# A graph network in two stages: the order of the prologue around its first convolutions

## The diff under test

GpSimd's first `power` does the small groups ahead of the large one, and DVE's calls follow that order. The fused weights of layers 2, 3 and 4 are multiplied behind the convolutions of chunk 0; ScalarE keeps an extra float32 copy of each (`kept`, in the memory of `s2`), and DVE forms the low halves from it in windows 3, 4 and 5. Idle transposes are added or enlarged in three places. The transfer of W2 is issued behind the second clearing of `ac`, and DVE normalises the fusion weights before it copies the small groups' second supports. Other lines follow from these.

```diff
--- before.py
+++ after.py
@@ -200,6 +200,7 @@
         wl = zg[:].rearrange("p o (l d) -> p (o l) d", d=D)[:, 0:LAYERS, :]
         wlt = cg[:].rearrange("p o (l d) -> p (o l) d", d=D)[:, 0:LAYERS, :]
         wit = ng[:, 0, 0:GATES]
+        kept = s2[:].rearrange("p (l q) d -> p l (q d)", l=3)
 
         st1, ag1 = sb("st1", [128, SLOTS, SB, 6]), sb("ag1", [128, SLOTS, SB, 2])
         rs1, nm1 = sb("rs1", [128, SLOTS, SB]), sb("nm1", [128, SLOTS, SB])
@@ -210,7 +211,7 @@
         PR, PH, PZ, PI, PT, PG, PL, PM = P
 
 
-        WF_BANKS = (3, 4, 6, 7, 3)
+        WF_BANKS = (3, 4, 6, 0, 3)
 
         ALONE = dict(adj=(P[0], P[2]), y=(P[5], P[4]), ha=(P[0], P[2]), hb=(P[5], P[3]), s=(P[4], P[1], P[0]),
                      o=(P[2], P[5]))
@@ -232,8 +233,8 @@
         ac_in = [sem(f"ac{c}_in") for c in range(CHUNKS)]
         ac_act_in = sem("ac_act_in")
         ac_pool_in = [sem(f"ac{c}_pool_in") for c in range(2)]
-        wit_ok, wlt_ok, table_ok, sub_ok, f0_ps, x0_ok, a0_ok = map(sem, (
-            "wit_ok", "wlt_ok", "table_ok", "sub_ok", "f0_ps", "x0_ok", "a0_ok"))
+        wit_ok, wlt_ok, table_ok, sub_ok, f0_ps, x0_ok, a0_ok, kept_ok = map(sem, (
+            "wit_ok", "wlt_ok", "table_ok", "sub_ok", "f0_ps", "x0_ok", "a0_ok", "kept_ok"))
         ident_ok, ac_zero, dve_c, pool_c, exp_ok = map(sem, ("ident_ok", "ac_zero", "dve_c", "pool_c", "exp_ok"))
         prep_t, prep_a, prep_f, prep_hi, prep_lo, fw_ok, b_ok = map(sem, (
             "prep_t", "prep_a", "prep_f", "prep_hi", "prep_lo", "fw_ok", "b_ok"))
@@ -313,8 +314,8 @@
             load_adj_rows(sp, 0, SP_ADJ, ac_in[0])
             load_x_rows(sp, 0, TA, xta_in)
             load_x_rows(sp, 0, XT_SP, xt_in)
+            sp.wait_ge(ac_zero, 2)
             sp.dma_start(w2[:], W2.rearrange("g (c h) d -> h g c d", c=HC)).then_inc(w2_in, 16)
-            sp.wait_ge(ac_zero, 2)
             load_adj_rows(sp, 1, SP_ADJ1, ac_in[1])
             for h in range(2):
                 load_half(sp, xn, x, h * CB // 2, x0_in[h])
@@ -370,7 +371,7 @@
             def power(c):
 
                 pool.wait_ge(deg_ok, c + 1)
-                for some in (slice(0, len(TA)), slice(len(TA), NT)) if c == 0 else (slice(0, NT),):
+                for some in (slice(len(TA), NT), slice(0, len(TA))) if c == 0 else (slice(0, NT),):
                     nc.gpsimd.tensor_tensor(dinv[:, c, some], safe[:, some], minus_half[:, some], ALU.pow).then_inc(pow_ok, 1)
 
             def spread(c):
@@ -503,6 +504,8 @@
 
                 act.wait_ge(prep_f, l + 1)
                 nc.scalar.copy(wf[:, l, 0, :], P[WF_BANKS[l]][:, 0:GATES]).then_inc(prep_hi, 1)
+                if l >= 2:
+                    nc.scalar.copy(kept[:, l - 2, :], P[WF_BANKS[l]][:, 0:GATES]).then_inc(kept_ok, 1)
 
             def adjacency(c):
 
@@ -535,6 +538,8 @@
             def second_a(c):
 
                 act.wait_ge(s_ps, 3 * c + 1)
+                if c == 1:
+                    act.wait_ge(prep_lo, 6)
                 nc.scalar.copy(s2[0:ROWS[0], 0:4, :],
                                banks(c)["s"][0][0:ROWS[0], :].rearrange("p (t d) -> p t d", t=4)).then_inc(sa_ok, 1)
 
@@ -589,8 +594,6 @@
             high_weights(1)
             load_rows(NG * HC + NG, b_ih.rearrange("(c h) -> c h", h=128))
             load_rows(NG * HC + NG + 3, b_hh.rearrange("(c h) -> c h", h=128))
-            high_weights(2)
-            high_weights(3)
             adjacency(0)
             neighbours(0)
             act.wait_ge(prep_t, 4)
@@ -604,6 +607,8 @@
             act.wait_ge(b_ok, 1)
             output_a(0)
             output_b(0)
+            high_weights(2)
+            high_weights(3)
             high_weights(4)
             nc.scalar.copy(maskc[:], P[3][:, GATES:GATES + B]).then_inc(prep_a, 1)
 
@@ -742,7 +747,7 @@
             def scaled_part(tiles):
 
                 part_ = slice(tiles[0], tiles[-1] + 1)
-                dve.wait_ge(pow_ok, 1 if tiles is TA else 2)
+                dve.wait_ge(pow_ok, 1 if tiles is TB else 2)
                 dve.wait_ge(prep_c, 4)
                 link(TT(dinv[:, 0, part_], dinv[:, 0, part_], zero[:, part_], ALU.mult))
                 if tiles is TB:
@@ -838,8 +843,14 @@
 
             def low_weights(l):
 
-                dve.wait_ge(prep_hi, l + 1 if l < 4 else l + 2)
-                TT(wf[:, l, 1, :], P[WF_BANKS[l]][:, 0:GATES], wf[:, l, 0, :], ALU.subtract).then_inc(prep_lo, 1)
+                if l < 2:
+                    dve.wait_ge(prep_hi, l + 1)
+                    product = P[WF_BANKS[l]][:, 0:GATES]
+                else:
+                    dve.wait_ge(prep_hi, l + 2)
+                    dve.wait_ge(kept_ok, l - 1)
+                    product = kept[:, l - 2, :]
+                TT(wf[:, l, 1, :], product, wf[:, l, 0, :], ALU.subtract).then_inc(prep_lo, 1)
 
             def half_norm1(visit, some):
 
@@ -890,25 +901,20 @@
                 last.then_inc(ln2_st, 1)
 
             degrees(0)
+            scaled_part(TB)
             low_weights(0)
             scaled_part(TA)
-            spread(0)
-            spread(1)
-            scaled_part(TB)
-            spread(2)
-            spread(3)
+            for t in TA:
+                spread(t)
             low_weights(1)
             adjacency(0)
             neighbours(0)
-            dve.wait_ge(prep_hi, 5)
+            dve.wait_ge(prep_hi, 3)
             TT(wh[:, 1, :], P[1][:, 0:GATES], wh[:, 0, :], ALU.subtract).then_inc(prep_lo, 1)
             dve.wait_ge(fw_in, 16)
             link(nc.vector.tensor_reduce(fmx[:], fw[:], AX.X, ALU.max, negate=True))
             TS(fw[:], fw[:], fmx[:], None, ALU.add).then_inc(sub_ok, 1)
             hidden_b0(0)
-            low_weights(2)
-            second_b1(0)
-            second_b2(0)
             dve.wait_ge(exp_ok, 1)
             link(nc.vector.reduce_sum(fsum[:], fw[:], AX.X))
             link(nc.vector.reciprocal(fsum[:], fsum[:]))
@@ -916,7 +922,8 @@
             dve.wait_ge(prep_a, 1)
             TT(gb[:], biasc[:, BI:BI + 2], biasc[:, BI + 3:BI + 5], ALU.add)
             TT(fb2[:], biasc[:, NG * HC:BI], fw[:], ALU.mult).then_inc(b_ok, 1)
-            low_weights(3)
+            second_b1(0)
+            second_b2(0)
             gather(0)
             ones(0)
             add_visit(0)
@@ -928,7 +935,6 @@
             add_visit(3)
             lo_state(0, PL)
             dve.wait_ge(prep_a, 2)
-            low_weights(4)
             lo_neighbours(0, PG)
             norm1(2)
             ones(1)
@@ -986,6 +992,8 @@
                     lo_neighbours(k + 2, PG)
                 if w.sg + 2 < CHUNKS and w.i == Plan.SCALED:
                     scaled(w.sg + 2)
+                if k in (3, 4, 5):
+                    low_weights(k - 1)
             final = B // SB - 1
             norm2(final - 3)
             leave(final - 1, PT)
@@ -1024,7 +1032,6 @@
 
                 pe.wait_ge(bda_ok, 1)
                 turn_adjacency(0, 0)
-                stay_warm(8, P[5])
                 pe.wait_ge(bdb_ok, 1)
                 turn_adjacency(0, 4)
                 turn_adjacency(0, 5)
@@ -1148,6 +1155,7 @@
             for i in range(3):
                 last = TR(P[0][:, i * 128:(i + 1) * 128], wir[:, i, :], ident[:])
             last.then_inc(prep_t, 1)
+            stay_warm(8, P[5])
             pe.wait_ge(wl_in, 16)
             for l in range(4):
                 TR(P[2][:, l * 128:(l + 1) * 128], wl[:, l, :], ident[:])
@@ -1158,10 +1166,11 @@
             last.then_inc(prep_t, 1)
             pe.wait_ge(wit_ok, 1)
             pe.wait_ge(wlt_ok, 1)
-            for l in range(4):
-                fused_weights(l)
-            stay_warm(6, P[5])
+            fused_weights(0)
+            fused_weights(1)
+            stay_warm(16, P[5])
             first_adjacency()
+            stay_warm(4, P[5])
             neighbours(0)
             nr = NG * HC + NG + 6
             pe.wait_ge(w_in, 16 * 4)
@@ -1179,14 +1188,15 @@
             output_b(0)
             pe.wait_ge(mask_in, 16)
             TR(P[3][:, GATES:GATES + B], maskr[:], ident[0:B, 0:B])
+            fused_weights(2)
+            fused_weights(3)
             fused_weights(4)
-            stay_warm(8, P[4])
             pe.wait_ge(gathered, ADDS)
             for visit in range(SLOTS):
                 back_visit(visit)
-            stay_warm(18, PR)
+            stay_warm(18, PG)
             for _ in range(12):
-                MM(PR[:, 0:128], wh[:, 0, 0:128], wh[:, 0, 128:256], start=True, stop=True)
+                MM(PG[:, 0:128], wh[:, 0, 0:128], wh[:, 0, 128:256], start=True, stop=True)
 
             def turn(bank, src):
                 for q in range(SB):
@@ -1219,6 +1229,7 @@
                     pe.wait_ge(ln1_dve, 1)
                 turn(bank, entering(visit)).then_inc(X_ps, 1)
 
+            pe.wait_ge(kept_ok, 1)
             enter(0, PL)
             pe.wait_ge(a0_ok, 1)
             aggregate(0, PG, entering(0))
@@ -1227,8 +1238,11 @@
```

(4 more changed lines are left out.)

## The computation

```python
def _L0_gnn_ref(x, adj, W1, b1, W2, b2, fusion_w):     # only nodes 0 to 24 of each graph
    norm_w = jax.nn.softmax(fusion_w)
    fused = jnp.zeros_like(x)
    for g, idx_list in enumerate(GROUPS):              # five groups of 25, 9, 7, 6 and 6 nodes
        idx = jnp.asarray(idx_list)
        x_g = x[:, idx, :]
        adj_g = adj[:, idx][:, :, idx]
        h = _graph_conv(x_g, adj_g, W1[g], b1[g])      # 128 -> 256, relu
        out_g = _graph_conv(h, adj_g, W2[g], b2[g])    # 256 -> 128, relu
        fused = fused.at[:, idx, :].add(norm_w[g] * out_g)
    return fused

def _graph_conv(x, adj, W, b):
    n = adj.shape[-1]
    A = adj + jnp.eye(n, dtype=adj.dtype)
    deg = jnp.sum(A, axis=-1)
    deg_safe = jnp.where(deg == 0, 1.0, deg)
    dinv = jnp.where(deg == 0, 0.0, deg_safe ** (-0.5))
    norm_adj = dinv[:, :, None] * A * dinv[:, None, :]
    support = jnp.einsum('bnd,de->bne', x, W)
    out = jnp.einsum('bnm,bme->bne', norm_adj, support) + b
    return jax.nn.relu(out)

def _L1_gnn_ref(x, adj, mask, weight, w_ih, w_hh, b_ih, b_hh):
    A = (adj != 0).astype(x.dtype)
    h = x
    for l in range(weight.shape[0]):                   # five layers
        m = jnp.einsum('bnd,de->bne', h, weight[l])
        agg = jnp.einsum('bij,bid->bjd', A, m)
        h = _gru_cell(agg, h, w_ih, w_hh, b_ih, b_hh)
    return h * mask[..., None]

x = _layernorm(x + _L0_gnn_ref(x, adj, ...), axis=-1)
x = _layernorm(x + _L1_gnn_ref(x, adj, nodemask, ...), axis=-1)
```

## The kernel as it stood

| | before |
|---|---|
| median of 3 runs | 537.79 us (537.71 to 539.58) |
| the profiled execution, its time and its span | 539.44 us, 537.2 us |
| mean granted TensorE clock | 0.985 |
| TensorE matmul busy | 516.6 us (96%) |
| DVE busy | 435.4 us (81%) |
| ScalarE busy | 368.5 us (69%) |
| GpSimd busy | 250.9 us (47%) |
| TensorE's share of the chain that ended last | 89% |

### Its profile

One profiled execution on the slowest core, in us unless ns is written; L12 is line 12 of the kernel. 1 busy time (PEld: TensorE's weight loads), 2 busy tenths in 40 slices (PEclk: granted clock), 3 DMA queues, 4 the chain that ended last, 5 costly groups with the idle time before them and its releaser, 6 DMA issues.

```text
span 537.2 us, 8518 instructions
## 1 busy us (share of the span) xinstructions
PE 516.6 (96%) x2991; PEld 442.1 (82%) x2991; DVE 435.4 (81%) x965; ACT 368.5 (69%) x681; POOL 250.9 (47%) x301
## 2 busy tenths in 40 slices
PE   7999999999999999999999999999999999999970
PEld 5888889888888889888888888888888888888850
DVE  4489765899979877889989986688988989778785
ACT  2448665767866676787785666687776678777644
POOL 6658513458532354457633243445552254423235
PEclk8999999999999999999999999999999999999995
DMA  5767610000000000000000000000000001000002
GB/s 143 185 181 201 162 33 5 1 1 0 2 1 0 6 27 21 21 20 21 1 1 1 1 0 22 21 20 21 0 2 1 1 1 35 25 21 0 1 0 79
DMA packets 35563, 17.29 MB, mean 32 GB/s; under 512 B 4305, under 2 KB 35482, under 8 KB 35522
## 3 DMA queue, kind: packets, MB, share of 16 engines
q1 hardware_dynamic: 32489, 15.12, 10.7%
q10 hardware_dynamic: 2393, 1.41, 1.0%
q0 software_dynamic: 640, 0.22, 0.3%
HBM read 12.54 MB, written 4.19 MB: 31 GB/s over the span
## 4 chain that ended last, share of the span: by engine, by line
PE 89%; DVE 4%; ACT 2%; POOL 1%; DMA 1%; issue 1%; ACTq 1%; POOLq 0%; DVEq 0%
PE p L1206 20%; PE p L1208 20%; PE p L1207 19%; PE p L1200 13%; PE p L1193 8%; PE p L1086 3%; PE p L1060 2%; PE p L1079 1%; PE p L1069 1%; PE p L1004 1%; DMA zg<-in_L_gnn_weight_dram 1%; PE p L1124 1%; DVE st L885 1%; DVE cg L969 1%; POOL rs L432 1%
## 5 line engine op out<-in xcount | busy, mean ns | idle before, releaser
L470 POOL TENSOR_TENSOR dg<-hT,ng 128x512 f32<-128x512 f32 x80 | 126.4, 1579 | 257.8 <-ACT ng L677 257.8
L1206 PE MATMUL p<-ghi,wf 128*128 128x512 f32 x240 | 101.1, 421 | 0.0
L1206 PE MATMUL p<-hhi,wh 128*128 128x512 f32 x237 | 99.7, 421 | 0.0
L1208 PE MATMUL p<-ghi,wf 128*128 128x512 f32 x240 | 94.4, 394 | 0.0
L1207 PE MATMUL p<-glo,wf 128*128 128x512 f32 x240 | 93.6, 390 | 0.0
L1208 PE MATMUL p<-hhi,wh 128*128 128x512 f32 x237 | 93.2, 393 | 0.0
L1207 PE MATMUL p<-hlo,wh 128*128 128x512 f32 x237 | 92.5, 390 | 0.0
L969 DVE SCALAR_TENSOR_TENSOR cg<-p,biasc,rg 128x512 f32<-128x512 f32 x80 | 59.8, 748 | 38.2 <-ACT rg L659 37.2
L659 ACT ACTIVATE rg<-p,gb 128x512 f32<-128x512 f32 x80 | 55.4, 692 | 34.4 <-PE p L1208 28.6
L677 ACT ACTIVATE ng<-cg,biasc 128x512 f32<-128x512 f32 x80 | 57.9, 723 | 22.9 <-DVE cg L972 22.6
L1200 PEld LDWEIGHTS p<-an,nat 128*128 128x128 f32 x512 | 66.9, 191 | 5.1
(11 more groups left out here) (147 smaller groups left out, 852.4 us busy)
## 6 DMA issues: line engine op xcount, KB each, us to landing
xn<-in_x_dram SPq DMA_DIRECT2D x8, 512.0 KB, 4.7
an<-in_adj_dram SPq DMA_DIRECT2D x8, 512.0 KB, 7.5
out_dram<-xn SPq DMA_DIRECT2D x16, 256.0 KB, 2.3
xt<-in_x_dram SPq DMA_DIRECT2D x16, 50.0 KB
w<-in_L_gnn_W_dram ACTq DMA_DIRECT2D x1, 640.0 KB, 4.8
w<-in_L_gnn_W_dram SPq DMA_DIRECT2D x1, 640.0 KB, 5.4
zg<-in_L_gnn_weight_dram ACTq DMA_DIRECT2D x1, 320.0 KB, 4.1
xt<-in_x_dram SPq DMA_DIRECT2D x8, 36.0 KB
```

What stands on the lines that cost most here:

```text
L470: nc.gpsimd.tensor_tensor(dg[:, w.k % 2, :], hT[:, w.slot, :], ng[:, w.k % 2, :], ALU.subtract).then_inc(d_ok, 1)
L1206: MM(bank[:], w[:, 0, cols], xhi, start=start, stop=False)
L1208: return MM(bank[:], w[:, 1, cols], xhi, start=False, stop=stop)
```

## Measured

New time over old: 0.9968, so close to no change.

| | before | after |
|---|---|---|
| median, 22 runs each | 539.26 us (537.71 to 540.84) | 537.51 us (536.90 to 538.95) |
| ratio after to before | | 0.9968, 95% interval 0.9958 to 0.9978 |
| profiled execution, time and span | 539.44 us, 537.2 us | 537.83 us, 535.8 us |
| mean granted TensorE clock | 0.985 | 0.987 |
| scaling of the adjacency starts | 16.43 us | 14.85 us |

The kernel is faster by 0.32%, about 1.7 us. The time is all made ahead of the first adjacency: from the start of the scaling to the first recurrent product it takes 37.85 - 16.43 = 21.42 us before and 36.29 - 14.85 = 21.44 us after.

The account below looks back on a forecast made before the run. The prediction took TensorE to bound the kernel from about 38 us on, so only an earlier start or interruptions count. Its terms, -1.2 to -2.1, -0.1 and +0.3, were summed to about -1.6 us: 536.2 us, range 535.0 to 537.8.

Parts of the forecast that it names:

- about 1.6 us gained, 536.2 us: Whole kernel: a gain of about 1.6 us to 536.2 us; chance 0.86 of staying within 0.5%.
- GpSimd's order lets the blocks come early: Prologue: small groups first, GpSimd expands their blocks while DVE does four large ones, until about 14.0 us.
- TensorE keeps two products, at half clock or at full clock: Prologue: products end near 12.0 us at half clock, 11.1 at full; scaling starts 1.2 to 2.1 us earlier.
- the convolutions shift as a block: Behind the adjacency scaling: the convolutions run back to back and shift with its start, 1.2 to 2.1 us earlier.
- 0.1 us from the earlier fusion factors: DVE's fusion factors before its copies: ScalarE's first output no longer waits 3.05 us, the second waits for TensorE; worth 0.1 us.
- the three late products fill TensorE while the gather runs: Behind the convolutions: three late fused-weight products fill TensorE during the gather; no separate size given.
- W2 is free, barely: W2's transfer goes out near 14.3 instead of 11.46 us, lands near 19.8, needed near 20.5: no cost.
- 0.3 us for three subtractions of 0.55 us in the windows: Windows 3 to 5: three subtractions of 0.55 us move in, where DVE has some room; charged 0.3 us.

## Looking back

### Why the prediction was right, and where not

**The cause.** Most of the measured gain is the clock of TensorE. In the kernel before, TensorE sat idle for 1.44 us in a wait for the layer weights at about 7 us, with two shorter waits behind it, and from about 9.6 to 13 us the granted clock read 0.50, that is 1.2 instead of 2.4 GHz. The end of the wait in the timeline, and a window of the slow stretch, in which the third number from the end is the granted clock:

```profile
8.06 0.66 PE L1153 MATMUL p<-ident,zg 128*128 128x128 f32 x4 [1.44 <-DMA zg<-in_L_gnn_weight_dram]
```

```profile
10.00:12.00 2.00, 2.00 (x4) 1.09 (x5) 0.07 (x1) 0.48 (x1) 2.00 (x2) 0.50 0.91 226
```

Four products of the layer weights, most of them in this stretch, took 4.43 us. With nothing but eight idle transposes, whose results nobody reads, put into that wait, they took 2.82 us and the kernel 1.1 us less (ratio 0.9979, 0.9968 to 0.9990), out of about 1.7 us for the whole change (0.9968, 0.9958 to 0.9978). The Trainium skill describes these two levels in "TensorE: Matmul & The Clock Gate", section "What's actually happening": the array's clock is held at half by default and released by activity. By that the idle transposes work as activity, and the traces agree: with them the clock read 1.00 through the wait and the products.

The eight traces point the same way. In the four kernels with idle transposes in that wait TensorE's clock did not fall ahead of the first adjacency; in the four without them it fell, in three by the record and in one by the durations of its matmuls. And in all eight the stretch from the first recurrent product to the end of the span took 499.35 to 499.79 us, so what tells these kernels apart lies ahead of it.

**Forecast: about 1.6 us gained, 536.2 us.** The size of the gain was right: scaling of the adjacency began 1.58 us earlier and the ratio stands for 1.7 us. Part of that is luck. The terms of the sum (-1.2 to -2.1, -0.1, +0.3) give -1.0 to -1.9 us, with a middle of -1.45 and not -1.6, and no run shows the 0.3 us among them. The 1.58 us come from an execution in which `w_hh` landed 1.5 us late; with two products put back, idle transposes in the wait and `w_hh` in time, scaling began at 14.25 us instead of 14.85. The absolute time was off by 1.3 us: it was predicted from a median of three runs (537.79 us), and with 22 runs the kernel before has 539.26, so the measured 537.51 lies just inside the range's upper end of 537.8.

**Forecast: GpSimd's order lets the blocks come early, and this stands beside TensorE's queue as a cause.** This step failed. With only the order changed the kernel before took 539.03 us against 538.94, ratio 1.0003: the blocks were ready at 13.9 us and TensorE came for them at 15.4. The changed kernel with the old order took 537.41 us, ratio 0.9971. The prediction compared the ends of both chains for the changed kernel (blocks at 14.0 us, TensorE at 13 or 14.5), but not for the kernel before. There GpSimd's last block ended at 15.19 us, while TensorE worked through its own queue and took the first small block at 15.65.

**Forecast: TensorE keeps two products, at half clock or at full clock.** The prediction saw the 0.62 in the window from 10 to 14 us but left open which level the change would have, and made that the width of its range (1.2 to 2.1 us). The changed kernel ran at full clock. The prediction did not ask what the eight idle transposes in the wait were worth alone, which was the question: alone they give two thirds of the gain. That two products leave the front did not matter while the clock was kept: with two products put back in place of ten idle transposes the kernel took 537.36 us, ratio 0.9965. Where the clock does fall, it did matter, as only two products then run slow: the kernel before with only the products moved took 537.97 us against 538.96 (ratio 0.9985, 0.9972 to 0.9997), and the changed kernel with its idle transposes as before took 537.78 against 538.94 (0.9980, 0.9968 to 0.9991). Both remedies act on the same loss, and their gains alone, 1.1 us and 0.8 to 1.0, overlap in the 1.7 of the whole.

**Forecast: the convolutions shift as a block.** Right: 21.42 us from the scaling to the first recurrent product before, 21.44 after.

**Forecast: 0.1 us from the earlier fusion factors.** About nothing. The first output no longer waits for DVE, but the gather that follows both outputs starts 12.82 us behind the scaling before and 12.83 after.

**Forecast: the three late products fill TensorE while the gather runs.** Right: they start at 27.20 us, and the transposes behind the gather start 14.56 us behind the scaling before and 14.57 after.

**Forecast: W2 is free, barely.** Free, and with some 2.5 us to spare: it landed in 4.6 us at about 18.4, and its first product ran at 20.90 us without a wait.

**Forecast: 0.3 us for three subtractions of 0.55 us in the windows.** The size of each was wrong, and the cost doesn't show. They took 1.01 us each, as the instructions on the tile `wf` in the changed kernel's trace show:

```profile
L853 DVE TENSOR_TENSOR wf<-s,wf x3: 1005/1012/1018, 64.9 to 79.7; 128x384 fp32r<-128x384 f32 x3
L853 DVE TENSOR_TENSOR wf<-p,wf x2: 549/552/556, 12.3 to 14.2; 128x384 fp32r<-128x384 f32 x2
```

(min, median and max in ns, then the first and the last start.) Yet TensorE was busy in all of the stretch from 62 to 86 us. From the first recurrent product to the end of the span it took 499.35 us before and 499.51 after, 0.16 us more, and less than two executions of one kernel differ by.

**What stays open.** Idle transposes alone gave 1.1 us and the whole change 1.7; the intervals overlap, and which part makes the rest, if any does, isn't settled. The order isn't needed for it, as the changed kernel with the old order has the whole gain. Neither the later W2 nor the removal of eight idle transposes was tried alone. These eight stood between the first and the second transpose of the adjacency, and in the trace of the kernel before with eight idle transposes added in the wait they took TensorE 1.04 us from 13.36, after GpSimd had begun its blocks at 13.09; scaling began there at 15.01 us, against 14.44 in the changed kernel with the old order.

Each kernel has one trace, and it needn't be typical. Of 32 runs of the kernel before, 11 took 537.40 to 538.36 us, the time of the kernel with only the idle transposes added (537.50 to 538.56), so by the times it seems to pay for the clock in about two thirds of its executions. The record of the clock doesn't explain each run: of these 32, the nine with a mean granted clock of 0.987 or more took 537.40 to 538.36 us, and 21 of the other 23 took over 538.5; but of 23 other runs of the same kernel two with 0.989 took over 541 us.

### What to carry to other kernels

Where a window shows a granted clock under 1.00, first ask what the engine did just before, and price the stretch by one row in it against the same operation elsewhere (1.11 us a product here, 0.7 at full clock). Idle transposes in a wait are the cheapest experiment and can be most of the cure. When a change does several things to a stage, compare the ends of the chains that meet there: an earlier one that isn't the last buys nothing, as with the reordered powers.

### What the runs showed of the hardware

The clock fell although TensorE had been idle for no more than 1.44 us at a stretch: after that wait in the kernel before, after 1.30 us with only the order changed, after 1.22 us with only the products moved, after 1.12 us in the changed kernel without its idle transposes, and after one of 0.59 us in the run with two products put back. A wait of 1.86 us in the changed kernel's own trace was followed by no fall. So a single idle time decides nothing here. By their times (one execution at 539.82 us, twelve at 537.15 to 537.82 with two products put back) the same program seems to fall in one execution and not in another.

The record of the granted clock can miss a fall. In the changed kernel with the idle transposes as before, it read 1.00 from 10 to 14 us while two products took 2.90 us and four transposes at 8.04 us took 1.11, against 1.46 and 0.66 in the changed kernel. "TensorE: Matmul & The Clock Gate" of the Trainium skill warns, in "Seeing it yourself", that the clock events of a trace aren't reliable; this case agrees.

DVE's subtraction with both inputs in SBUF took 1.01 us where the one with an input in PSUM took 0.55. The timeline of the changed kernel shows GpSimd's own subtraction beside each of the three, the first of them here:

```profile
63.89 1.62 POOL L471 TENSOR_TENSOR dg<-hT,ng 128x512 f32<-128x512 f32 x1 [5.58 <-ACT ng L682]
...
64.92 1.01 DVE L853 TENSOR_TENSOR wf<-s,wf 128x384 fp32r<-128x384 f32 x1
...
65.85 0.68 DVE L867 TENSOR_TENSOR hlo<-hT,hhi 128x512 fp32r<-128x512 f32 x1
```

GpSimd ends at 63.89 + 1.62 = 65.51 us, and DVE 0.42 us later, at 65.93. The second (72.32 and 72.75) and the third (80.29 and 80.71) have the same distance within 0.01 us, so the instruction seems to start its work only when GpSimd's is done. Two inputs in SBUF are not slow by themselves: the larger subtraction in the last line has both there too, ran while GpSimd was idle, and took 0.68 us. No run takes GpSimd's subtraction away. The Trainium skill says in "VectorE: DVE Perf Modes", section "Two Vector instructions with no wait between them", that a Vector instruction with two SBUF inputs reads the second through an interface shared with GpSimd; this agrees with it.
